# Global attention: a new order of energies, values and maxima on TensorE

## What was changed

The list is now built from a string that is walked once for each unit. It has 25 `E`, 25 `V`, 15 `M`, one each of `F`, `Q` and `T`, and three `X`, at which one more pair of maxima is put as long as five such pairs haven't been. At first three `E` come before the first `V`, then one `E` and one `V` by turns. The maxima stand in seven lumps of `MM`, three steps apart, and one single `M` ahead of the last `V`. `T` follows the last `E`, one step after the seventh lump. Nothing else is changed; `bank_order` is run on the new list.

```diff
+        UNIT_ORDER = ("EEEVEVEFVEVMMEVEXVEVMMEVE"
+                      "VEVMMEXVEVEQVMMEVEVEXVMME"
+                      "VEVEVMMEVEVEVMMETVVMV")
+
         def global_order():
-            queue = [(i, n) for i in range(1, UNITS) for n in range(PAIRS)]
-            def pairs(n):
-                got = []
-                for _ in range(min(n, len(queue))):
-                    i, k = queue.pop(0)
-                    got.append(("M", i, k))
-                    if k == PAIRS - 1:
-                        got.append(("L", i, 0))
-                return got
-
+            maxima = [(i, n) for i in range(1, UNITS) for n in range(PAIRS)]
+            lead, projected = LEAD, 2
             work = [("Q", 0, 0), ("Q", 0, 1)] + [("M", 0, n) for n in range(PAIRS)] + [("L", 0, 0)]
             work += [("Q", 1, 0), ("Q", 1, 1), ("T", 0, 0), ("T", 0, 1)]
-            for g in range(UNITS * GROUPS):
-                j, r = divmod(g, GROUPS)
-                steps = [GROUP * r + k for k in range(GROUP)]
-                work += [("E", j, k) for k in steps]
-                if r == GROUPS - 1 and j + 1 < UNITS:
-                    work += [("T", j + 1, 0), ("T", j + 1, 1)]
-                work += [("V", j, steps[0])]
-                if r == 0 and j >= 1:
-                    work += [("F", j - 1, 0)]
-                work += [("V", j, steps[1])]
-                work += pairs(3)
-                work += [("V", j, k) for k in steps[2:]]
-                if g < LEAD:
-                    work += pairs(1)
-                if r == 2 and j + 2 < UNITS:
-                    work += [("Q", j + 2, 0), ("Q", j + 2, 1)]
+            for j in range(UNITS):
+                step = {"E": 0, "V": 0}
+                for kind in UNIT_ORDER:
+                    if kind in "EV":
+                        work.append((kind, j, step[kind]))
+                        step[kind] += 1
+                    elif kind == "F" and j >= 1:
+                        work.append(("F", j - 1, 0))
+                    elif kind == "T" and j + 1 < UNITS:
+                        work += [("T", j + 1, 0), ("T", j + 1, 1)]
+                    elif kind == "Q" and projected < UNITS:
+                        work += [("Q", projected, 0), ("Q", projected, 1)]
+                        projected += 1
+                    elif maxima and (kind == "M" or kind == "X" and lead > 0):
+                        lead -= kind == "X"
+                        i, n = maxima.pop(0)
+                        work.append(("M", i, n))
+                        if n == PAIRS - 1:
+                            work.append(("L", i, 0))
             return work + [("F", UNITS - 1, 0)]
```

## What the kernel has to compute

```python
h = _L0_tok_ref(x, ...)                                  # shifted-window attention, 8 heads
h = h + _L0_attn_ref(_layernorm(h, axis=-1), Wq, Wk, Wv) # global attention, where the change acts
h = h + _L0_ffn_ref(_layernorm(h, axis=-1), ...)         # top-2 of 8 experts, chosen for a whole image

def _L0_attn_ref(x, Wq, Wk, Wv):     # x is (4, 3136, 64)
    q = jnp.einsum('bnd,ed->bne', x, Wq)
    k = jnp.einsum('bnd,ed->bne', x, Wk)
    v = jnp.einsum('bnd,ed->bne', x, Wv)
    energy = jnp.einsum('bqd,bkd->bqk', q, k)
    att = jax.nn.softmax(energy, axis=-1) * x.shape[-1] ** (-0.5)
    return jnp.einsum('bqk,bkv->bqv', att, v)
```

## Where the time went without the edit

| | us |
|---|---|
| median of 3 runs | 1034.56 (1033.77 to 1039.45) |
| the profiled execution | 1032.32 |
| its span | 1030.5 |
| TensorE busy | 945.4 |
| VectorE busy | 746.8 |
| ScalarE busy | 645.6 |

### One profiled run, no edit

One profiled execution on the slowest core, in us unless ns is written; L12 is line 12 of the kernel. 1 busy time (PEld: TensorE's weight loads), 2 busy tenths in 40 slices (PEclk: granted clock), 3 DMA queues, 4 the chain that ended last, 5 costly groups with the idle time before them and its releaser, 6 DMA issues.

```text
span 1030.5 us, 29036 instructions
## 1 busy us (share of the span) xinstructions
PE 945.4 (92%) x11923; PEld 601.7 (58%) x11923; DVE 746.8 (72%) x1588; ACT 645.6 (63%) x1428; POOL 214.8 (21%) x287
## 2 busy tenths in 40 slices
PE   4689999748999999999999999999999999999992
PEld 3567877614566566655566656655666555765551
DVE  6479999876777778777778776777777767424774
ACT  3578989604666666666666667666666666645771
POOL 2346665620000000000000000000000000101785
PEclk9899999957999999999999999999999999999997
DMA  9640000000000000000000000000000000001233
GB/s 153 79 54 4 3 4 4 4 1 1 2 1 2 2 2 2 2 1 2 2 1 3 1 2 1 2 2 2 2 2 2 2 1 2 2 1 43 70 90 94
DMA packets 48746, 16.71 MB, mean 16 GB/s; under 512 B 44200, under 2 KB 48360, under 8 KB 48616
## 3 DMA queue, kind: packets, MB, share of 16 engines
q1 hardware_dynamic: 48192, 14.28, 8.5%
q10 hardware_dynamic: 424, 0.58, 0.2%
HBM read 11.51 MB, written 6.49 MB: 17 GB/s over the span
## 4 chain that ended last, share of the span: by engine, by line
PE 78%; ACT 7%; DVE 6%; issue 4%; POOL 2%; SPq 2%; DMA 1%; ACTq 0%; POOLq 0%; DVEq 0%
PE banks L1081 24%; PE bank L1063 22%; PE bank L1003 6%; ACT scr L776 4%; PE banks L1063 3%; PE bank L1158 2%; ACT scr L723 2%; DVE scr L1411 2%; PE bank L912 2%; PE banks L875 2%; PE bank L1147 1%; PE bank L992 1%; PE banks L1003 1%; DVE scr L1336 1%; PE bank L930 1%
## 5 line engine op out<-in xcount | busy, mean ns | idle before, releaser
L776 ACT ACTIVATE scr<-bank,sc 128x320 f32<-128x320 f32 (+1 forms) x830 | 367.3, 544 | 136.1 <-PE bank L1063 136.1
L1411 DVE TENSOR_REDUCE scr<-bank 128x1 f32<-128x512 f32 x506 | 315.9, 681 | 81.0 <-PE bank L1003 78.6
L1081 PE MATMUL banks<-scr,xv 128*64 128x320 f32 (+1 forms) x1920 | 297.1, 434 | 0.1
L1063 PE MATMUL bank<-scr,xt 128*64 128x320 f16 (+1 forms) x3320 | 260.5, 299 | 1.6 <-DVE scr L1423 1.3
L1063 PEld LDWEIGHTS bank<-scr,xt 128*64 128x64 f16 x3320 | 187.2, 110 | 57.3 <-ACT scr L776 10.9
L604 POOL TENSOR_TENSOR ln_s<-ln_s,nhalf 128x5 f32<-128x5 f32 x50 | 60.0, 1200 | 660.8 <-DVE ln_s L1209 589.8
L1081 PEld LDWEIGHTS banks<-scr,xv 128*64 128x64 f32 x1920 | 126.1, 137 | 95.1 <-issue 13.2
L1003 PE MATMUL bank<-xt,scr 64*128 64x512 f16 x506 | 99.7, 391 | 11.1 <-DVE scr L1411 5.3
L1411 DVE TENSOR_REDUCE scr<-banks 128x1 f32<-128x512 f32 x94 | 64.2, 683 | 34.4 <-PE bank L1003 34.3
L776 ACT ACTIVATE scr<-banks,sc 128x320 f32<-128x320 f32 (+1 forms) x130 | 70.8, 544 | 26.6 <-PE banks L1063 26.6
L1336 DVE TENSOR_SCALAR scr<-scr,cs 128x320 f32<-128x320 f32 x160 | 72.0, 496 | 1.3 <-ACT scr L702 1.3
(11 more groups left out here) (241 smaller groups left out, 1329.6 us busy)
## 6 DMA issues: line engine op xcount, KB each, us to landing
scr<-in_x SPq DMA_DIRECT2D x6, 756.0 KB, 8.1
tokens<-scr SPq DMA_DIRECT2D x20, 160.0 KB, 2.1
out<-tokens SPq DMA_DIRECT2D x52, 56.0 KB
scr<-in_experts SPq DMA_DIRECT2D x8, 129.0 KB, 2.1
scr<-in_x SPq DMA_DIRECT2D x2, 476.0 KB, 7.9
scr<-in_x SPq DMA_DIRECT2D x2, 280.0 KB, 6.2
cs<-in_cst ACTq DMA_DIRECT2D x1, 342.0 KB, 4.5
wt<-in_wts SPq DMA_DIRECT2D x1, 299.0 KB, 4.2
```

The costliest lines, as they stand in the source:

```text
L776: a.activation(p32[g % NP][:, HF * hf:HF * hf + half(i)], out_bank("E", i, k, hf)[:, 0:half(i)], ACT.Exp, scale=sc[:, 1:2]).then_inc(S["ex ...
L1063: l = t.matmul(bk_[64 * side:64 * side + 64, 0:n], xt[:, c0:c0 + 64], q[i % 3][:, n * hf:n * hf + n], start=j == 0, stop=j == 1)
L1081: l = t.matmul(bank[4][64 * hf:64 * hf + 64, 0:half(i)], xv[:, kt, :], p32[s % NP][:, HF * hf:HF * hf + half(i)], start=k == 0, stop=k == ...
L1411: v.tensor_reduce(mxk[i % 2][:, n // NKC, k:k + 1], out_bank("M", i, n, side)[:, 0:KC], AX.X, ALU.max).then_inc(S["job_used"], 1)
```

## Timing with the edit

The kernel now needs 0.74% more time.

| | median us | range | ratio to before (95% interval) |
|---|---|---|---|
| before | 1037.02 | 1033.77 to 1039.45 | |
| new order | 1043.71 | 1041.66 to 1045.04 | 1.0074 (1.0053 to 1.0095) |

The new order is 0.7% slower, 6.7 us between the medians. Its profiled execution took 1043.65 us, with a span of 1041.8 us. That is 11.3 us more than the profiled span before: 7.4 us of it lie in the global stage, and 3.8 us ahead of the stage, where nothing was changed. What follows is read inside the stage.

What follows compares the result with a forecast made beforehand. It took TensorE to bound the twenty global units: +0.54 - 0.8 + 0.9 = +0.6 us a unit, about +12 us, less hidden waits +10 us, so 1044 us, with 1025 to 1055 us as the range.

Steps and rivals of the forecast that it cites:

- the wait ahead of the units: At a unit's end: shifts queue behind a lump's four reductions, so TensorE waits 0.9 us in each of nineteen units.
- the price of the lumps: In each unit: eight lumps instead of five, 0.18 us a lump for its turns, 0.54 us more.
- energies and values can alternate for nothing: In TensorE's order of steps: going from energies to values and back has no price.
- 0.56 us for a step: In TensorE's values: a step takes 0.56 us, from 1.67 us for three.
- the waits given back: In a unit's five groups: waits for banks are 1.1 us, an estimate, and 0.8 us of them come back.
- 0.10 us of waiting in one group of energies: In the kernel before: ten banks of energies take 2.77 us where 320 columns need 2.67, the rest waiting.
- waits that the new wait would hide: Over the global stage: the wait at the unit's end hides waits behind it, bringing about +12 us to +10 us.
- The side that was named as the strongest against it: Waits for banks are larger in other units and all vanish, shifts come sooner: about 1024 us; faster had chance 0.28.

## Review

### Why the new order is 7 us slower, and where the prediction was right and wrong

**The main cause is a wait of TensorE ahead of a unit's first energies.** A lump is a few pairs of banks with maxima in a row; the `T` entry is the matmuls that write the finished maxima in rows. VectorE adds the rows of maxima to the queries of the next unit (the two shifts, 1.01 us), and the unit's first energies need them. In the new order the lump of two pairs of maxima just ahead puts four reductions, 2.48 us, into VectorE's queue in front of the shifts, while TensorE needs only about 3.1 us from that lump to the next unit. The shifts end 4.0 us after the lump's start, and TensorE waits 0.97 us in the unit read, 17.9 us over 18 units. With the `T` entry alone moved ahead of that lump the kernel took 1026.6 us, 0.9% under the kernel before; with a lump of three pairs there, six reductions ahead of the shifts instead of four, it took 1069.1 us, with 39.0 us of this wait. The time moves with this one wait in both directions. The Trainium skill ("PSUM — Partial Sum Buffer", Engine vs sequencer instructions) says that VectorE's queue is strictly first in, first out. The trace agrees: the shifts' data was written by matmuls that started at 485.40, and they started at 487.57, 0.03 us after the fourth reduction's end.

**The account.** Over the global stage, in us, the new order against the one before:

| | us | read from |
|---|---|---|
| wait for the shifts | +17.9 | gaps ahead of the units, 17.9 against 0.0 |
| turns of 55 more lumps | +10.7 | 0.10 us into a lump, 0.107 us out of it, less 0.7 us in the steps behind lumps, which now are mostly energies (0.02 us longer) and not values (0.05 us longer) |
| waits for banks inside lumps | -16.0 | maxima and rest, 96.0 against 106.1, with 55 turns back put in |
| waits in the energies | -4.4 | 3.2 against 7.6 |
| other waits in the values | -0.7 | 1.3 against 2.0 |
| sum | +7.5 | 709.4 - 702.0 = 7.4 |

**Right: the wait ahead of the units.** The prediction put the shifts at 3.9 us after the last full lump's start, TensorE at 3.0 us, and so the wait at 0.9 us a unit. Measured were 4.0, 3.1 and 0.97 us. It gave it to nineteen units; it came in eighteen, since the maxima run out inside the nineteenth, and so no lump stands ahead of the last shifts.

**Right: the price of the lumps, and that energies and values can alternate for nothing.** It took 0.18 us for a lump's two turns, and 0.54 us a unit for three more lumps. Measured were 0.21 us for the turns, and 10.7 / 20 = 0.54 us a unit in all. It saw no price from energies to values and back, and there is none: a step of values takes 0.538 us in runs and in alternation. Its 0.56 us for a step was the mean of three of which the first, behind a lump, took 0.59 us; the 0.05 us are a part of the turn back that it didn't count.

**Wrong in size: the waits given back.** It put the waits for banks at 1.1 us a unit, from one lump and one group of energies, and expected 0.8 us of them back. Measured were 16.0 us back in the lumps, and 5.1 us more in the energies and values, 21.1 / 20 = 1.05 us a unit; which engine released each of the 5.1 us was not followed. Its reading of 0.10 us of waiting in one group of energies was half the energies' own pace: the five steps took 2.77 us, of which 2.72 us are five times 0.543 us. With this its sum is 0.54 - 1.05 + 0.90 = +0.39 us a unit, about 7.5 us over the twenty, and not the 12 us that it added up to. It then took 2 us off for waits that the new wait would hide. With the shifts ahead of the lump the energies did wait 1.7 us more, which is of that size, but no run shows that it is the same waits.

Luck had a part in the number: 1044 us is 10 us above a median of 1034.6 us, which further runs put at 1037.0 us, so that the measured 1043.7 us lies nearer to the forecast than the measured difference of 6.7 us does.

The side that was named as the strongest against it, waits for banks that are larger elsewhere and all gone, with shifts that come sooner, came by half: the waits given back were larger, but the shifts came 0.1 us later than reckoned. Its time of 1024 us is near what the order reaches (1026.6 us) once the shifts don't wait.

**Which part of the new order frees the banks.** The old groups of five steps, with lumps of two pairs and of one, had no wait in the lumps, but paid for 88 more of them, and their energies waited 5.2 us more than before: 1041.4 us. Alternation with lumps of three pairs and the shifts in time took 1039.6 us: such a lump holds six of seven banks, the energies right behind it wait for VectorE, and the energies took 291.5 us against 271.5 with lumps of two. So the size of the lumps takes the waits out of them, and alternation keeps the energies from waiting only together with lumps of two. That the runs of values behind a lump are what covered the reductions in groups of five is argued from the order of the rows; no run tests it alone.

### What to carry to other kernels

Where an engine works off one order of entries, look at every entry whose result something waits for, and count what stands ahead of it in that engine's queue: a short operation of 1.0 us behind 2.5 us of work that nobody needed yet cost 18 us here, and moving one letter of the order gave 17 us back. Weigh the size of a lump that fills buffers against the buffers left for the work right behind it: here two pairs held four of the seven banks and left enough, and three pairs held six and did not. Count the turns against it: a change of shape and back cost 0.21 us, and ten small lumps a unit cost more than the waits that they removed. And read a repeated step by its place: a mean over three steps hid that only the one behind a change of shape was longer.

### What the runs showed of the hardware

- A turn of TensorE from matmuls of 128 rows by 64 columns to ones of 64 rows by 128 columns cost 0.10 us, and the turn back 0.107 us, the same in every order. The step behind the turn back was longer too, by 0.05 us for values (0.589 against 0.538) and by 0.02 us for energies (0.567 against 0.543). Between energies (f16) and values (f32), both 128 by 64, no price was to be seen.
- In the page of the new order a load of 64 columns of weights takes 137 ns in f32 and 110 ns in f16:

```profile
L1060 PEld LDWEIGHTS bank<-scr,xt 128*64 128x64 f16 x3296 | 181.8, 110 | 145.1 <-issue 48.6
...
L1078 PEld LDWEIGHTS banks<-scr,xv 128*64 128x64 f32 x1920 | 129.2, 137 | 16.8 <-issue 1.6
```

The Trainium skill ("TensorE: Matmul & The Clock Gate", LDWEIGHTS) puts a load at its columns divided by 1.2, in ns, which makes 53 ns for 64 columns, an estimate from that page. These rows show more than twice that, by the time from a record's start to its end, and the measured durations decide.
- VectorE's reduction of 512 columns takes 0.68 us alone, and four in a row 2.48 us, 0.62 us each.
